# A two-layer kernel with time mixing, attention and routed experts: the first layer written out in four merged streams, its experts sparse, its time mixing relative to the running maximum

## The chip, the cores and the metric

The kernel runs on one core of a Trainium2 chip. The metric is the device time of one execution in microseconds, the median of the runs shown. Nothing but the core's own engines (TensorE, VectorE, ScalarE, GpSimd, SyncE) and its 16 DMA engines is involved.

## The reference

The input is x of 16 rows (a row is one batch entry) of 512 tokens with 128 channels. Each of the two layers computes `xn = layernorm(x)`, `s = first branch(xn)`, `g = silu(second branch(xn))` and hands on `x + s * g`. In the first layer s is time mixing, and the second branch is a dense path plus a sparse path:

```python
# time mixing (weights Wk, Wv, Wr, Wo), shifted by one token
xk = x * time_mix_k + xx * (1.0 - time_mix_k)        # xv, xr alike
def step(carry, kv):
    p, q, o = carry
    no = jnp.maximum(o, u + kt)
    A = jnp.exp(o - no); Bc = jnp.exp(u + kt - no)
    y = (A * p + Bc * vt) / (A * q + Bc)
    no2 = jnp.maximum(w + o, kt)
    A2 = jnp.exp(w + o - no2); B2 = jnp.exp(kt - no2)
    return ((A2 * p + B2 * vt, A2 * q + B2, no2), y)
rwkv = sr * wkv(time_decay, time_first, k, v)         # then @ Wo.T

# dense path: causal attention of 16 heads of 8 dims, then a gated unit of width 512
h = x + rmsnorm(o @ wo, attn_norm_w)
ffn = jax.nn.silu(h @ w1) * (h @ w3) @ w2
return h + rmsnorm(ffn, ff_norm_w)

# sparse path: top 2 of 8 experts of width 128
probs = jax.nn.softmax(xt @ router_w, axis=-1)
topw, topi = jax.lax.top_k(probs, K)
g = jax.nn.silu(jnp.einsum('td,edh->eth', xt, ew1)) * jnp.einsum('td,edh->eth', xt, ew3)
eo = jnp.einsum('eth,ehd->ted', g, ew2)
return rmsnorm(moe_out, moe_norm_w)
```

The second layer has attention of 8 heads and 16 experts with a capacity; the change leaves it as it is.

## The kernel before

`build` calls `build_layer` for the first layer and `second_layer` for the second. Each layer has one instruction list per engine; all engines run through the same ordered list of named steps, each executing its own part of a step, and semaphores join them.

The first layer (`build_layer`) works row by row. `plan_of` writes one period of the list by hand: a "front" list (normalise, transpose, router, queries and keys split in three bf16 parts, dense experts, the rows' score maxima) for row i+1 and a "back" list (exponentials, values, time mixing, output projection, feed-forward, result) for row i, merged by the weights of `PACE`, with the normalising of row i+2 as "next". `all_rows` runs that period in a loop over the rows. Front and back have three PSUM banks each, passed on in order (`Slot`). Queries and keys go to DRAM and come back as stacks of six copies (SyncE, step "stacks"), half the heads in the lower and half in the upper 64 partitions; each of two query stacks has zeros in the other half, so every score matmul uses all 128 partitions (lines 623 and 647). The causal mask is added by a matmul with the identity (lines 626 and 673). The maxima of the scores are taken on VectorE (line 1121), turned, sent through DRAM and enter the stacks as further rows. All 8 experts are computed for all tokens: gate and up (`project`, line 547), hidden times the token's weight, spread by a matmul with `pick`, and down into one bank (line 608). Time mixing is VectorE work: a scan for the running maximum (line 1175), four differences, exponentials, two scans, products and a reciprocal of 512 elements (line 1208); its shifted inputs are mixed on GpSimd (lines 930 to 932). The activations are Silu, Tanh and Exp.

The second layer (`second_layer`, from line 1374) writes out all rows: `side_by_side` merges attention of row r, the front of row r+2 with the maxima of row r+1, and an extra stream (routing in row 0, expert quads in rows 6 to 12, combinations in the last rows). Tokens are scattered to their experts' slots by 128 indirect DMAs on GpSimd (line 1848), experts run on quads of four tiles of 128 slots with weights loaded by tile, and results are gathered by indirect DMAs (line 1880).

## Time and profile before

| | us |
|---|---|
| median of 3 runs | 3005.28 (3002.48 to 3013.81) |
| the profiled execution, whole | 2995.46 |
| its span, first to last instruction | 2993.8 |
| TensorE busy | 2155.8 (72%) |
| VectorE busy | 1702.6 (57%) |
| ScalarE busy | 1137.9 (38%) |
| GpSimd busy | 633.6 (21%) |

The mean granted TensorE clock is 0.847 of full speed. A busy share is a mean over stages with different limits, so the stages are read one by one: windows give the busy time of each engine in a stretch, the waits say which engine stood still for which, the groups by line give the mean time of one instruction of a kind, and the timeline shows how far apart two instructions start. PE is TensorE's matmul side, PEld its weight load, DVE VectorE, ACT ScalarE, POOL GpSimd, SP SyncE. An f32 matmul appears as two records.

### The profile page before, as it was taken

The page shows a single profiled execution, that of the slowest core. Times are in us where ns is not written, and L with a number is a line of the kernel's source. Part 1 is how long each engine was busy: PE and PEld are TensorE (multiplying, and loading weights), DVE is VectorE, ACT ScalarE, POOL GpSimd, SP SyncE. Part 2 cuts the span into 40 slices and gives each one's busy share as a digit, 9 for nine tenths or more (in the row PEclk, how much of TensorE's full clock was granted, in tenths as well). Part 3 has the DMA queues.
Part 4 walks back from the last instruction along what each step waited for, and adds up shares of the span by engine and source line. Part 5 has one row for each costly group of instructions (what it writes and reads, how often), then busy time and mean ns, then how long its engine had stood idle before and what let it go on. Part 6 is the DMA issues. An engine that isn't in the chain of part 4 may idle for free. (4 is left out here: it accounts for less than half of the span.)

```text
span 2993.8 us, 39345 instructions
## 1 busy us (share of the span) xinstructions
PE 2155.8 (72%) x12572; PEld 1146.7 (38%) x12572; DVE 1702.6 (57%) x3407; ACT 1137.9 (38%) x2338; POOL 633.6 (21%) x787
## 2 busy tenths in 40 slices
PE   4778786777778677787867777787645875999653
PEld 1334343333333333343433333333333443767431
DVE  4655665565665556566655656655358652554463
ACT  1234151433415243341514334151433553555443
POOL 1101010110101011010101101010020675444576
PEclk9688898888978888897988888887767997999886
DMA  3010010101001010100101010010030224555443
GB/s 91 5 37 28 25 45 26 36 18 36 28 25 41 30 36 18 36 28 25 45 26 36 18 36 28 25 37 15 16 91 9 68 74 124 172 169 163 117 111 91
DMA packets 117861, 155.95 MB, mean 52 GB/s; under 512 B 14540, under 2 KB 96892, under 8 KB 114396
## 3 DMA queue, kind: packets, MB, share of 16 engines
q1 hardware_dynamic: 70768, 73.42, 7.9%
q0 software_dynamic: 23168, 63.99, 7.5%
q10 hardware_dynamic: 23772, 16.88, 1.8%
q8 instruction: 50, 0.82, 0.1%
q14 instruction: 103, 0.84, 0.1%
HBM read 100.56 MB, written 53.67 MB: 52 GB/s over the span
## 5 line engine op out<-in xcount | busy, mean ns | idle before, releaser
L1121 DVE TENSOR_REDUCE row_max<-front 128x1 f32<-128x512 f32 (+3 forms) x704 | 418.9, 637 | 238.0 <-PE front L626 236.7
L623 PE MATMUL front<-k_stack,q_stack 128*128 128x128 bf16 (+3 forms) x1024 | 265.7, 375 | 314.9 <-DVE row_max L1121 180.1
L866 ACT ACTIVATE probs<-back 128x512 f32<-128x512 f32 x640 | 347.4, 595 | 153.0 <-PE back L673 152.4
L647 PE MATMUL back<-q_stack,k_stack 128*128 128x512 bf16 (+3 forms) x1024 | 221.1, 334 | 120.2 <-ACT probs L866 90.1
L1947 DVE TENSOR_REDUCE row_max_second<-front_second 128x1 f32<-128x512 f32 (+3 forms) x352 | 204.4, 634 | 76.3 <-PE front_second L1632 74.8
L623 PEld LDWEIGHTS front<-k_stack,q_stack 128*128 128x128 bf16 x1024 | 73.8, 101 | 440.3 <-issue 289.2
L915 POOL TENSOR_SCALAR root_of<-ssum 128x4 f32<-128x4 f32 x48 | 11.2, 234 | 1051.1 <-ACT sq L846 1051.1
L1773 ACT ACTIVATE probs_second<-back_second 128x512 f32<-128x512 f32 x320 | 173.3, 593 | 128.7 <-PE back_second L1677 128.6
L823 ACT ACTIVATE hidden_f<-back 128x512 f32<-128x512 f32 x64 | 38.2, 597 | 408.7 <-PE back L547 408.7
L915 POOL TENSOR_SCALAR root_of<-meanvar 128x4 f32<-128x4 f32 x16 | 3.2, 198 | 885.0 <-DVE meanvar L1004 885.0
L647 PEld LDWEIGHTS back<-q_stack,k_stack 128*128 128x128 bf16 x1024 | 88.2, 104 | 251.1 <-issue 139.3
L1652 PE MATMUL back_second<-q_second,k_second 128*128 128x384 bf16 (+3 forms) x512 | 104.7, 321 | 76.0 <-ACT probs_second L1773 47.7
L687 PE MATMUL values_bank<-probs,v 128*32 128x512 f32 (+3 forms) x2048 | 152.7, 439 | 0.0
L1848 POOL DMA_INDIRECT expert_in<-normed_second,slot_id_second x128 | 123.4, 964 | 116.7 <-DVE expert_id_second L2038 75.1
L608 PE MATMUL experts_sum<-hidden_e,we_down 128*128 128x512 f32 x256 | 143.7, 644 | 1.3 <-DVE hidden_e L1111 1.3
L547 PE MATMUL back<-hT,w 128*128 128x512 f32 x256 | 142.9, 688 | 0.7 <-ACT hT L775 0.7
L626 PE MATMUL front<-future_key,identb 128*128 128x128 bf16 (+2 forms) x704 | 139.8, 291 | 0.0
L1629 PE MATMUL front_second<-k_second,q_second 112*128 112x128 bf16 (+3 forms) x512 | 105.5, 315 | 47.5 <-DVE row_max_second L1947 29.6
L547 PE MATMUL front<-xnT,we_gate 128*128 128x512 f32 x256 | 137.4, 619 | 0.0
L1880 POOL DMA_INDIRECT late_second<-expert_out,slot_id_second x128 | 126.6, 989 | 45.9 <-issue 40.1
L547 PE MATMUL front<-xnT,we_up 128*128 128x512 f32 x256 | 132.6, 600 | 3.4 <-DVE split_rest L1027 3.4
L775 ACT ACTIVATE hT<-back 128x512 f32<-128x512 f32 x16 | 9.6, 597 | 328.5 <-PE back L529 328.5
(289 smaller groups left out, 4162.2 us busy)
## 6 DMA issues: line engine op xcount, KB each, us to landing
normed_second<-in_moe_w POOLq DMA_DIRECT2D x144, 192.0 KB, 3.1
qk_scratch<-parts SPq DMA_DIRECT2D x32, 384.0 KB, 3.1
expert_in<-zeros ACTq DMA_DIRECT2D x16, 640.0 KB, 5.1
normed_second<-expert_in POOLq DMA_DIRECT2D x36, 256.0 KB, 3.7
expert_out<-late_second POOLq DMA_DIRECT2D x36, 256.0 KB, 2.8
q_stack<-qk_scratch SPq DMA_DIRECT2D x32, 192.0 KB
k_stack<-qk_scratch SPq DMA_DIRECT2D x32, 192.0 KB
...
```

The lines of the kernel that those rows point to most:

```text
L547: pe.matmul(slot.tile[0:rows, :], w, src, start=True, stop=True).then_inc(slot.full, 1)
L608: pe.matmul(SUM.tile[:], we_down[:, e, :], hidden_e[:, e % 2, :], start=(e == 0), stop=last)\
L623: pe.matmul(banks[half][:, c, 0:(i + 1) * P], Q[half][:, j0 + c, i * P:(i + 1) * P], K[:, j0 + c, 0:(i + 1) * P], start=(c == 0), stop=False)
L626: pe.matmul(banks[half][:, :, i * P:(i + 1) * P], identb[:], future_key[:].unsqueeze(1).to_broadcast([P, count, P]), start=False, stop=True)\
L647: pe.matmul(dst, K[:, j, kb * P:(kb + 1) * P], Q[half][:, j, kb * P:T], start=first, stop=False)
L687: mm = pe.matmul(OUT.tile[32 * c:32 * c + 32, kb * P:T], V[:, kb, 4 * g + c, :], src, start=(kb == 0), stop=(kb == 2), skip_group_check=True)
L866: act.activation(probs[:, g % 2, 2 * u + half, :], slot.tile[:], ACT.Exp).then_inc(slot.taken, 1)
L1121: dve.tensor_reduce(row_max[:, i, h0:h0 + heads], src[:, :, 0:(i + 1) * P], AX.X, ALU.max)\
L1773: act.activation(probs[:, g % 2, 2 * u + half, :], back[use].tile[:], ACT.Exp).then_inc(back[use].taken, 1)
L1848: pool.indirect_dma_start(out=xe_dram, out_offset=bass.IndirectOffsetOnAxis(slot_id[:, k, n:n + 1], 0), in_=xn[:, n, :], in_offset=None).t ...
L1880: pool.indirect_dma_start(out=y[:, r % 2, k, i * C:(i + 1) * C], out_offset=None, in_=eo_dram, in_offset=bass.IndirectOffsetOnAxis(slot_id ...
L1947: dve.tensor_reduce(row_max[:, i, h0:h0 + heads], src[:, :, 0:(i + 1) * P], AX.X, ALU.max)\
```

## The change

`build_layer`, `plan_of`, `merged`, `spread` and `Slot` go; `first_layer` takes their place, in the manner of `second_layer`. `first_plan` writes out all 16 rows and merges four streams by the costs of `FIRST_COST`: attention of row r; stacks and maxima of row r+1 with the front of row r+2; time mixing of row r followed by the tail (output projection, feed-forward) of row r-1; and an extra stream: routing in row 0, 34 expert quads in rows 3 to 8, two combinations a row in rows 9 to 15. `drained_in_time` moves a step forward where the four front banks would otherwise be full. Back has three banks, values one.

Experts are sparse without a capacity: all rows' normalised tokens are kept, scattered after row 0 by 128 indirect DMAs on GpSimd into slots sorted by expert, and gathered 8 DMAs a row. A normalised row is loaded and normalised a second time for attention. The dense path's result and the time-mixing branch go to DRAM and come back at the combination. SyncE loads the experts' weights by a value that it reads from `expert_id`.

Scores and maxima use 48 or 51 of 64 partitions, the two halves of the heads at partitions 0 and 64 in turn; the masks are two matmuls of 64 partitions, one of them narrower. There are two query and two key stacks in turn. Feed-forward down gives tokens by rows and needs no transposes. Time mixing subtracts the running maximum before each token from the key once; the four arguments are one tensor-scalar operation each, clipped at zero, and the products with the value run on GpSimd. Silu becomes Tanh and two VectorE operations. At the end SyncE clears the layer's semaphores.

```diff
-def plan_of(layer, heads, experts, ffn_units):
...
-                def project(use, w, src, rows=P):
-
-                    slot = slots[use]
-                    slot.claim(pe, row, use)
-                    pe.matmul(slot.tile[0:rows, :], w, src, start=True, stop=True).then_inc(slot.full, 1)
...
-                def expert_weight(e):
-                    if e == 0:
-                        front["weights"].drawn(pe, row, "weights")
-                    project(("weight", e), pick[:, e, :], weightT[:])
...
-                    for c in range(count):
-                        for half in range(2):
-                            pe.matmul(banks[half][:, c, 0:(i + 1) * P], Q[half][:, j0 + c, i * P:(i + 1) * P],
-                                      K[:, j0 + c, 0:(i + 1) * P], start=(c == 0), stop=False)
...
-                def shifted_mix():
-
-                    front["xnT"].drawn(pool, row, "xnT")
...
-                    link(dve.tensor_tensor_scan(o_now, w.to_broadcast([P, T]), k, NEG, ALU.add, ALU.max))
-                    dve.scalar_tensor_tensor(out=expo[:, 0, :], in0=o_before, scalar=w, in1=o_now,
-                                             op0=ALU.add, op1=ALU.subtract)
-                    dve.tensor_tensor(expo[:, 1, :], k, o_now, ALU.subtract).then_inc(expo_args, 1)
-                    link(dve.scalar_tensor_tensor(out=t1[:], in0=k, scalar=u, in1=o_before, op0=ALU.add, op1=ALU.max))
-                    dve.tensor_tensor(expo[:, 2, :], o_before, t1[:], ALU.subtract)
-                    dve.scalar_tensor_tensor(out=expo[:, 3, :], in0=k, scalar=u, in1=t1[:],
-                                             op0=ALU.add, op1=ALU.subtract).then_inc(expo_args, 1)
...
+    def front(r):
+        if r >= rows:
+            return []
+        return [("norm_row", r), ("row_T", r), rest, ("qk", r), ("split1", r), ("split2", r), rest, ("split3", r), ("keep", r)]
+
...
+    def time_mix(r):
+        if r >= rows:
+            return []
+        return [("mix", r, 0), ("mix", r, 1), rest, rest, ("rkvr", r, 0), ("mix", r, 2), ("state1", r), ("rkvr", r, 1), ("state2", r),
+                ("rkvr", r, 2), ("state3", r), rest, rest, ("state4", r), rest, rest, rest, ("state5", r), rest, ("s", r)]
+
+    def tail(r):
+        if r < 0:
+            return []
+        out = [("oproj", r), rest, rest, ("h", r), rest, rest, ("hT", r), rest]
+        out += [("ffn", r, f) for f in range(ffn_units)]
+        return out + [rest, ("ffn_down", r), rest, rest, ("pre", r)]
...
+    def experts(q0, q1):
+        out = [("ld", 0), ("ld", 1)] if q0 == 0 else []
+        for q in range(q0, q1):
+            out.append(("xe", q))
+            if q:
+                out.append(("dn", q - 1))
+            if q + 2 < quads:
+                out.append(("ld", q + 2))
+            out.append(("gu", q))
+            if q == quads - 1:
+                out.append(("dn", q))
+        return out
+
+    def combine(r0, r1):
+        out = []
+        for r in range(r0, r1):
+            out += [("gather", r), rest, rest, rest, ("combine1", r), ("combine2", r), rest, rest, ("combine3", r), rest, ("combine4", r)]
+        return out
...
+    order += merge(first, [*front(0), ("stacks", 0), *front(1), *maxima(0)])
+    routing = [("choose", 0, n) for n in range(3)] + [("choose", 1, 0), ("odds", 0), ("choose", 1, 1), ("choose", 1, 2)]
+    routing += [("rank", 0), ("odds", 1), ("rank", 1), ("choice_weights",)] + [("place", n) for n in range(4)]
+    quads_in, combined_from = range(3, 9), 9
+    for r in range(rows):
+        extra = routing if r == 0 else []
+        if r in quads_in:
+            n = r - quads_in[0]
+            extra = experts(quads * n // len(quads_in), quads * (n + 1) // len(quads_in))
+        elif r >= combined_from:
+            extra = combine(2 * (r - combined_from), 2 * (r - combined_from) + 2)
+        first = [("stacks", r + 1)] if r + 1 < rows else []
+        first += [*front(r + 2), *maxima(r + 1), *([rest] * 10)]
+        if r + 3 < rows:
+            first.append(("xr", r + 3))
+        order += merge(attention(r), first, time_mix(r) + tail(r - 1), extra)
+        if r == 0:
+            order += [("scatter", n) for n in range(rows)]
+    last, left = groups * rows - 1, 2 * (rows - combined_from)
+    order += [("turn", last - 1), ("values", last), *combine(left, left + 1), ("turn", last), ("attnT", rows - 1)]
+    order += merge(tail(rows - 1), combine(left + 1, rows - 1)) + combine(rows - 1, rows)
+    return order
+
+
...
+                    e = sp.value_load(expert_id[j % P:j % P + 1, j // P:j // P + 1], min_val=0, max_val=E - 1)
+                    sp.dma_start(wts[:, 4 * (q % 3) + t], moe_w[e]).then_inc(tile_loaded[q % 3], 16)
...
+            def max_unit(r, n):
+                q, k = Q[r % 2], K[r % 2]
+                if n == 0:
...
+                for c in range(heads):
+                    for half in range(2):
+                        rows = slice(64 * half, 64 * half + COPIES * D)
+                        pe.matmul(dst[half][:, c, 0:(i + 1) * P], q[rows, j0 + c, i * P:(i + 1) * P],
+                                  k[rows, j0 + c, 0:(i + 1) * P], start=(c == 0), stop=False)
+                for sub in range(2):
+                    for half in range(2):
+                        rows, key = slice(64 * half, 64 * half + 64), 64 * sub
+                        mm = pe.matmul(dst[half][:, :, i * P + key:(i + 1) * P], row_of[rows, sub, :],
+                                       future_key[rows, sub, key:P].unsqueeze(1).to_broadcast([64, heads, P - key]),
+                                       start=False, stop=(sub == 1))
+                        if sub:
+                            mm.then_inc(bank[half].full, 1)
...
+                    rows = slice(64 * half, 64 * half + COPIES * D + PARTS)
+                    pe.matmul(dst, k[rows, j, kb * P:(kb + 1) * P], q[rows, j, kb * P:T], start=first, stop=False)
...
+            def ffn_down(r):
+                use = ("ffn_down", r)
+                bank, ready = front[use], ("ffn_up", r, NF - 1)
+                front[ready].drawn(pe, ready)
+                for f in range(NF - 1):
+                    front[("ffn_up", r, f)].drawn(pe, ("ffn_up", r, f))
+                bank.claim(pe, use)
+                for i in range(NB):
+                    for f in range(NF):
+                        mm = pe.matmul(bank.tile[:, i * P:(i + 1) * P], hidden[:, f, i * P:(i + 1) * P], w2[:, f, :],
+                                       start=(f == 0), stop=(f == NF - 1))
...
+            def scatter(r):
+                if r == 0:
+                    pool.wait_ge(placed, 1)
+                    pool.wait_ge(slots_zeroed, 16 * (B // 2))
+                for n in range(NB * r, NB * r + NB):
+                    for k in range(2):
+                        pool.indirect_dma_start(out=xe_dram, out_offset=bass.IndirectOffsetOnAxis(slot_id[:, k, n:n + 1], 0),
+                                                in_=xn[:, n, :], in_offset=None).then_inc(scattered, 16)
+
+            def shifted_mix(r, n):
+                m = 3 * r + n
+                if n == 0:
+                    pool.wait_ge(setup_done, 1)
+                    front[("row_T", r)].drawn(pool, ("row_T", r))
+                if m >= 2:
+                    use = ("rkvr", (m - 2) // 3, (m - 2) % 3)
+                    front[use].filled(pool, use)
+                dst, row = mix[:, m % 2, :], xnT[:, r % 3, :]
+                pool.tensor_scalar(mix_part[:], row[:, 0:T], omix[:, n:n + 1], 0.0, ALU.mult, ALU.add)
+                link(pool.tensor_scalar(dst, row[:, 1:], cols[:, 2 + n:3 + n], 0.0, ALU.mult, ALU.add))
+                pool.tensor_tensor(dst, dst, mix_part[:], ALU.add).then_inc(mix_ready, 1)
...
+            def gather(r):
+                if r == 0:
+                    for n in range(2):
+                        pool.wait_ge(ye_stored[n], 16 * ((QUADS + 1 - n) // 2))
+                else:
+                    pool.wait_ge(out_ready, r)
+                for i in range(NB):
+                    for k in range(2):
+                        pool.indirect_dma_start(out=y[:, k, i * C:(i + 1) * C], out_offset=None, in_=eo_dram,
+                                                in_offset=bass.IndirectOffsetOnAxis(slot_id[:, k, NB * r + i:NB * r + i + 1], 0))\
+                            .then_inc(gathered, 16)
...
+            def state_arguments(r):
+                bank, use = front[("rkvr", r, 0)], ("rkvr", r, 0)
+                bank.filled(dve, use)
+                link(dve.tensor_tensor_scan(o_all[:, 1:], decay[:].to_broadcast([P, T]), bank.tile[:], NEG, ALU.add, ALU.max))
+                dve.tensor_tensor(k_rel[:], bank.tile[:], o_all[:, 0:T], ALU.subtract).then_inc(bank.taken, 1)
+                bank.drawn(dve, use)
+                if r >= 2:
+                    front[("ffn_down", r - 2)].filled(dve, ("ffn_down", r - 2))
+                dve.tensor_scalar(expo[:, 0, :], k_rel[:], decay[:], 0.0, ALU.subtract, ALU.min)
+                dve.tensor_scalar(expo[:, 1, :], k_rel[:], cols[:, 1:2], 0.0, ALU.add, ALU.min)
+                dve.tensor_scalar(expo[:, 2, :], k_rel[:], decay[:], 0.0, ALU.subtract, ALU.max)
+                dve.tensor_scalar(expo[:, 3, :], k_rel[:], cols[:, 1:2], 0.0, ALU.add, ALU.max).then_inc(expo_args, 1)
+                dve.wait_ge(expo_args, r + 1)
+
+            def state_sums(r):
+                dve.wait_ge(expo_ready, 2 * r + 2)
+                dve.tensor_tensor_scan(q_all[:, 1:], expo[:, 2, :], expo[:, 0, :], 0.0, ALU.mult, ALU.add)
+                dve.wait_ge(bv_ready, r + 1)
+                dve.tensor_tensor_scan(p_all[:, 1:], expo[:, 2, :], k_rel[:], 0.0, ALU.mult, ALU.add).then_inc(sums_ready, 1)
...
+            def denominator(r):
+                link(dve.tensor_tensor(expo[:, 2, :], expo[:, 3, :], q_all[:, 0:T], ALU.mult))
+                link(dve.tensor_tensor(expo[:, 2, :], expo[:, 2, :], expo[:, 1, :], ALU.add))
+                front[("rkvr", r, 2)].drawn(dve, ("rkvr", r, 2))
+                link(dve.scalar_tensor_tensor(out=er[:], in0=er[:], scalar=1.0, in1=expo[:, 2, :], op0=ALU.add, op1=ALU.mult))
+
+            def quotient(r):
+                link(dve.reciprocal(k_rel[:], er[:]))
+                dve.wait_ge(parts_summed, r + 1)
+                dve.tensor_tensor(rwkvT[:], rwkvT[:], k_rel[:], ALU.mult).then_inc(rwkv_ready, 1)
+                dve.wait_ge(rwkv_ready, r + 1)
...
+                dve.wait_ge(ffn_tanh, NF * r + f + 1)
+                dve.scalar_tensor_tensor(out=h, in0=h, scalar=1.0, in1=gate_bank.tile[:], op0=ALU.add, op1=ALU.mult)\
+                    .then_inc(gate_bank.taken, 1)
+                up.filled(dve, ("ffn_up", r, f))
+                gate_bank.drawn(dve, ("ffn_gate", r, f))
+                dve.scalar_tensor_tensor(out=h, in0=h, scalar=0.5, in1=up.tile[:], op0=ALU.mult, op1=ALU.mult).then_inc(up.taken, 1)
...
+        first_layer(nc, a, a["x"], between, xe0_dram, eo0_dram, xe_dram.rearrange("(b p r) c -> b p (r c)", b=B, p=P),
...
-        build_layer(nc, a, 0, a["x"], between, xe_dram.rearrange("(b p r) c -> b p (r c)", b=B, p=P),
```

## Rows read from the trace of the kernel before

**Rows 1.** Instructions of tile x_out, first layer: ns min/median/max, first and last start.
```profile
L1240 DVE SCALAR_TENSOR_TENSOR x_out<-gate,back x16: 686/687/689, 252.0 to 2181.1; 128x512 f32<-128x512 f32 x16
L885 ACTq DMA_DIRECT2D between<-x_out x16: 388/445/474, 253.6 to 2182.6; - x16
```

**Rows 2.** Windows: stretch, its length, busy PE, PEld, DVE, ACT, POOL, clock, DMA.
```profile
252.00:2181.00 1929.00, 1437.60 (x7384) 689.37 (x7384) 1126.29 (x2204) 707.03 (x1496) 197.76 (x242) 0.85 0.09 29
2344.80:2373.20 28.40, 22.86 (x206) 13.96 (x205) 15.89 (x32) 15.37 (x28) 21.69 (x23) 1.00 0.26 77
2582.90:2625.10 42.20, 38.75 (x348) 29.65 (x352) 22.74 (x42) 23.53 (x43) 18.41 (x30) 1.00 0.59 171
```

**Rows 3.** Waits from 450 to 2100 us: total us, times, longest us.
```profile
DVE row_max L1121 <- PE front L626: 180.4, 239, 6.1
PE front L623 <- DVE row_max L1121: 143.5, 195, 0.9
...
PE front L623 <- DMA q_stack<-in_no_max: 105.9, 13, 8.8
```

**Rows 4.** Timeline of TensorE at full clock: start us, us, what.
```profile
45.37 1.02 PE L547 MATMUL front<-xnT,we_gate 128*128 128x512 f32 x2
46.23 1.02 PE L547 MATMUL front<-xnT,we_up 128*128 128x512 f32 x2
...
2356.81 0.60 PE L1582 MATMUL back_second<-ident_second,attnU_second 128*128 128x128 f32 x4
2357.24 0.60 PE L1629 MATMUL front_second<-k_second,q_second 112*128 112x512 bf16 x2
2357.68 0.28 PE L1632 MATMUL front_second<-future_key_second,identb_second 128*128 128x128 bf16 x2
...
2363.08 2.36 PE L1697 MATMUL out_second<-probs_second,v_second 128*32 128x512 f32 x32
2365.37 0.50 PE L1629 MATMUL front_second<-k_second,q_second 112*128 112x384 bf16 x2
```

**Rows 5.** Groups by line, second layer's gate and up: busy us, mean ns, idle before.
```profile
L1723 PE MATMUL front_second<-normed_second 128*128 128x128 f32 x576 | 73.1, 281 | 0.7 <-ACT normed_second L1747 0.7
```

**Rows 6.** Groups by line of VectorE and GpSimd, first layer.
```profile
L1121 DVE TENSOR_REDUCE row_max<-front 128x1 f32<-128x512 f32 (+3 forms) x704 | 418.9, 637 | 238.0 <-PE front L626 236.7
L1208 DVE RECIPROCAL t<-expo 128x512 f32<-128x512 f32 x16 | 53.6, 3353 | 0.6
L1178 DVE TENSOR_TENSOR expo<-kv,o_all 128x512 f32<-128x512 f32 x16 | 22.6, 1415 | 0.0
L1180 DVE TENSOR_TENSOR expo<-o_all,t 128x512 f32<-128x512 f32 x16 | 11.1, 692 | 0.5
L1253 DVE COPY xn_kept<-xn 128x512 f32<-128x512 f32 x16 | 6.7, 419 | 0.0
...
L932 POOL TENSOR_TENSOR mix<-mix_b,mix_a 128x512 f32<-128x512 f32 x48 | 67.6, 1408 | 4.0
```

**Rows 7.** Groups by line of ScalarE, first layer.
```profile
L866 ACT ACTIVATE probs<-back 128x512 f32<-128x512 f32 x640 | 347.4, 595 | 153.0 <-PE back L673 152.4
...
L866 ACT ACT_TABLE_LOAD x16 | 20.5, 1283 | 2.9 <-issue 2.7
```

**Rows 8.** Timeline of GpSimd, second layer: first and last scatter, a weight load, a gather.
```profile
2329.10 1.24 POOL L1848 DMA_INDIRECT expert_in<-normed_second,slot_id_second  x1 [75.15 <-DVE expert_id_second L2038]
...
2493.09 0.95 POOL L1848 DMA_INDIRECT expert_in<-normed_second,slot_id_second  x1 [0.30 <-issue]
...
2498.29 0.54 POOL L1865 DMA_DIRECT2D normed_second<-in_moe_w  x1 [0.59 <-issue]
...
2859.43 0.94 POOL L1880 DMA_INDIRECT late_second<-expert_out,slot_id_second  x1 [0.30 <-issue]
```

**Rows 9.** Timeline, second layer: first exponentials on ScalarE, slowest routing step on VectorE.
```profile
2265.01 1.08 ACT L1773 ACTIVATE probs_second<-back_second 128x512 f32<-128x512 f32 x2 [3.67 <-PE back_second L1677]
...
2288.07 4.70 DVE L1986 TENSOR_TENSOR late_second<-late_second,top_second 128x1024 bf16<-128x1024 f32 x1
```

1857 lines of the change are left out of this document (874 added, 983 removed).

## The prediction

> **What bounds the kernel now.** I read the windows first, then the waits, then single instructions. The first layer's last output leaves at 2182.6 us; the second layer takes the last 811. The 15 row periods between the first and the last output last (2181.1 - 252.0) / 15 = 128.6 us [rows 1]. In that stretch TensorE is busy 1437.6 / 15 = 95.8 us a row, VectorE 75.1, ScalarE 47.1, GpSimd 13.2, at a granted clock of 0.85 [rows 2]: no engine is full. The waits say why: VectorE waits for the maxima's scores (180.4 us over 13 rows), TensorE waits for VectorE to empty the banks (143.5) and for the stacks that come back from DRAM (105.9, 8 a row) [rows 3]. The lists of front and back, three banks each, hand a row to and fro, and neither engine is covered by the other. So the row is TensorE's work times the stalls of its order, 128.6 / 95.8 = 1.34. The second layer, whose order is merged over rows, has 28.4 us for 22.9 of TensorE (1.24) in a row of attention alone, and 42.2 for 38.8 (1.09) where expert quads fill in [rows 2].
>
> **TensorE, part by part.** At the full clock two 512-column bf16 matmuls take 0.44 us up to the next start, 0.43 ns a column; a 512-column f32 matmul 0.86, four transposes 0.43, a group of values 2.3 [rows 4]. Counted so, a row before is: scores and maxima with masks 57,344 columns, 24.7; values 9.2; nine groups of transposes 3.9; 41 wide f32 matmuls (24 for the eight dense experts) 35.3; the eight weight rows 1.8; small projections 3.8. That is 79, or 93 at 0.85, against 95.8 measured, so the count can be trusted.
> Removed: 24 wide matmuls, 20.6 a row, and the weight rows. Added: 34 quads in rows 3 to 8, each with 12 matmuls of 73.1 / 288 = 0.254 as in the second layer [rows 5] and four transposes: 3.5, with gaps 3.7, so 21 in each of six rows.
> Scores and maxima now use half the array's rows: 65,536 columns, the two halves issued in turn. No row of the trace has two halves of rows side by side. The nearest is values, where four blocks of 32 columns share the array: 16 f32 matmuls of together 5120 columns in 2.3 us, where one after the other they would need 8.6 [rows 4]. I take it that the halves overlap as those quarters do: 14.1 us. If they don't: 28.2. Feed-forward down keeps its columns (16 x 0.254 = 4.1) and loses its transposes. A plain row is then 14.1 + values 9.2 + seven groups of transposes 3.0 + 13 wide f32 11.2 + 4.1 + three projections 2.8 + 0.4 = 44.8, at 0.85 52.7. With quads it is 65.8, and at 0.95 (the second layer has 1.00 there [rows 2]) 69.
> Each step from half to full array is a change of shape. The full-width matmul behind the values (128x32) starts before their modelled end, with no idle [rows 4]; so I take the change as free. The Trainium skill (TensorEngine Tiling (Array Packing), Key Properties) says that a change of tiling mode drains TensorE; no row here shows a gap for it, and what it would cost is rival three.
>
> **VectorE.** Maxima 418.9 / 16 = 26.2 [rows 6], unchanged. Splits 3.5, normalising 2.2. Time mixing: three scans 3.7, five two-input operations at 0.69, 3.4, the reciprocal 3.35 [rows 6], and four new tensor-scalar operations that the trace doesn't show at this size: between an SBUF copy (0.42) and a two-input operation (0.69) I take 0.5, as they have one input: 2.0; sum 12.5. Feed-forward 8 x 0.69 instead of 4 (Tanh takes the place of Silu), scalings 2.3. Together 52. GpSimd now does nine two-input operations a row and VectorE's meet them: a VectorE difference beside the mixing took 1.42 where its like takes 0.69 [rows 6]. Four such meetings, 3 us (bounds 0 and 13 x 0.73 = 9.5): 55. A quad adds 1.37, so 63 in rows 3 to 8; two combinations add 10, so 65 in rows 9 to 15. Gone: the dense experts' 21 passes of 0.69, 14, and the small routing steps of each row, which become one pass of 26 us in row 0 (half the second layer's size, whose slowest step takes 4.7 [rows 9]).
> ScalarE: 40 exponentials 347.4 / 16 = 21.7, all else 18, under 51 with quads; two table loads of 1.28 a row vanish [rows 7]. Hidden behind the other two.
>
> **GpSimd, the step that is moved.** A row keeps the 13.2 of now less a root and gains six two-input operations of 1.41 [rows 2, 6]: 20, hidden. But the 128 scatters are queued after row 0 and before row 1's mixing. The second layer's ran from 2329.10 to 2494.04, 1.26 each, 165 us [rows 8]; there GpSimd has no part in attention. Here one of TensorE's first steps of row 1 waits for the mixing behind them, and all engines execute the list in order: some 5 us are covered, 160 are lost. The gathers, 8 a row at 0.94 + 0.30 [rows 8], come twice in rows 9 to 15 and hold up mixing or roots by 10 us each, and ScalarE reaches the first weighing about 8 too early; part of that lies in the stall factor, I add 6 a row.
> SyncE: the stacks are loaded a row earlier (they were the 8 us wait, now covered), and it issues 34 x 4 expert weights. At 0.54 + 0.59 each (GpSimd's issue [rows 8]) a quad costs 5, 28 a row, and the stacks 8, of 80: hidden, since loads are two quads ahead. If that cover failed, the quad's 5 us would stand in each step.
>
> **The sum.** Up to the first exponential the second layer needs 2183 to 2265, 82 us [rows 1, 9]. Here there are twice the maxima (22 units; 11 more at about 1.5) and more set-up: 105 (95 to 115). Row 0: (52 - 8 + 26 + 3) x 1.16 = 85. Plain rows: 55 x 1.24 = 68 (60 at 1.09, 74 at 1.34). Row 1: 68 + 160. Row 2: 68. Rows 3 to 8: 69 x 1.16 (between 1.09 and 1.24, both engines being loaded) = 80, six 480. Rows 9 to 15: 65 x 1.24 + 6 = 86, seven 602. Drain: combination 14 alone 24 (gathers 10, landing, then 11 of short steps), the tail of row 15 about 32, combination 15 behind it 26, turns 2: 84. First layer: 105 + 85 + 228 + 68 + 480 + 602 + 84 = 1652. Clearing semaphores at its end isn't shown; the nearest is the 2.2 us before VectorE's first instruction, which hold nine increments: some 90 at most that price are 20, I take 5, low bound 0. Second layer unchanged: 811. Span 2468, with the 1.7 us around it 2470; the profiled execution was 0.33% under the median, so 2478.
>
> **Rivals.** *Two: the halves don't overlap.* For: unseen here. Against: quarters do. Plain TensorE 58.9 / 0.87 = 68, row 83; with quads 84 x 1.16 = 98; combining 90. First layer 105 + 90 + 243 + 83 + 588 + 630 + 84 = 1823: 2650. *Three: a change of array shape drains.* A pair of 512-column matmuls lasts 0.60, 0.16 beyond the next start [rows 4]; some 48 changes a plain row cost 8 us, 82 with quads 14. Plain row +7, quads +17, combining +3: +144, 2620. *Four: the mixed streams fill as the quads do in the second layer*, 1.09 everywhere and no extra at the gathers: plain 60, quads 75, combining 72; 97 + 80 + 220 + 60 + 450 + 504 + 75 = 1486: 2312. For it: more streams to choose from. Against: two engines near equal. *Five: slower.* Four front banks serve maxima (two a unit), feed-forward, mixing and quads alike; if TensorE always waits for VectorE to empty them and the reverse, a row is their sum: 108, with quads 132, combining 134: 105 + 126 + 268 + 108 + 792 + 938 + 84 = 2421, in all 3250. It decides from a mean row of (2995 - 1.7 - 816 - 105 - 84 - 160) / 16 = 114 us. Against: 95.8 + 75.1 overlap in 128.6 even now.
>
> **Chances.** Forecast 0.52 (own range 2390 to 2570), two 0.16, three 0.08, four 0.17, five 0.05, and 0.02 for ending near the old time. The range takes in two, three and most of four: 2300 to 2700. About 0.5% is what a measurement of this kernel can tell from no change: faster 0.93, same 0.01, slower 0.06.
>
> **What would show it.** A hole of about 160 us in TensorE, VectorE and ScalarE behind row 0 with GpSimd scattering (right: the moved step; absent: four). Score pairs starting within a few ns of each other (two falls) or one behind the other. Gaps at each change of shape (three). Rows of 68, 80 and 86 us by the output of the turned attention; VectorE at 75 to 80% in them. ScalarE's table loads gone. What would make it wrong are above all the stall factors, each percent of which is 12 us, and the first 105 us.

## The result

The changed kernel takes 2796.26 us, the median of 4 runs (2793.74 to 2801.51), against 3005.38 before: 0.930 of the time, 95% interval 0.928 to 0.9325. The forecast was 2478, its range 2300 to 2700. The sign was right, the size was not: 209 us were gained where 527 were forecast.

The profiled execution took 2794.89 us, its span is 2793.2 at a mean granted clock of 0.784 (0.847 before). The windows of the changed kernel, in the columns of [rows 2]; a row runs from its first exponential to that of the next: row 0, row 1, row 2, rows 3 to 8 (quads), of these rows 4 to 7, rows 9 to 15 (combinations), of these rows 10 to 13, and the drain.

```profile
128.90:217.60 88.70, 51.50 (x438) 26.17 (x438) 65.93 (x102) 32.93 (x60) 10.80 (x10) 0.67 0.09 31
217.60:457.50 239.90, 61.01 (x538) 33.39 (x538) 51.84 (x88) 38.13 (x82) 140.98 (x148) 0.61 0.14 49
457.50:545.50 88.00, 60.62 (x538) 33.40 (x538) 50.47 (x88) 38.25 (x82) 17.53 (x20) 0.79 0.11 37
545.50:1193.40 647.90, 477.14 (x4180) 320.04 (x4180) 350.39 (x596) 285.27 (x588) 133.85 (x146) 0.85 0.32 99
668.00:1084.20 416.20, 320.39 (x2797) 214.31 (x2798) 234.79 (x398) 190.46 (x393) 88.34 (x98) 0.87 0.34 104
1193.40:1903.20 709.80, 442.45 (x3592) 238.87 (x3592) 394.36 (x731) 298.02 (x732) 256.55 (x275) 0.75 0.23 72
1299.40:1709.10 409.70, 263.28 (x2152) 143.31 (x2152) 238.63 (x448) 175.55 (x429) 143.38 (x157) 0.75 0.25 76
1903.20:1982.00 78.80, 21.20 (x100) 12.07 (x100) 18.74 (x44) 12.84 (x49) 22.16 (x26) 0.63 0.21 63
```

Laid beside the terms of the forecast's sum, in us:

| | forecast | measured | difference |
|---|---|---|---|
| up to the first exponential | 105 | 128.9 | +24 |
| row 0 | 85 | 88.7 | +4 |
| row 1, with the scatters | 228 | 239.9 | +12 |
| row 2 | 68 | 88.0 | +20 |
| rows 3 to 8 | 480 | 647.9 | +168 |
| rows 9 to 15 | 602 | 709.8 | +108 |
| drain | 84 | 78.8 | -5 |
| the rest: clearing and second layer | 816 | 811.2 | -5 |
| span | 2468 | 2793.2 | +325 |

So the error is no single event. Nearly all of it lies in rows 2 to 15: 20 us in row 2, 28 in each row with quads, 15 in each with combinations. What TensorE waited for up to 1982 us, in the columns of [rows 3]:

```profile
PE front_first L511 <- POOL mix_first L909: 178.0, 11, 158.7
PE front_first L559 <- DMA k_first<-qk_first: 145.9, 14, 26.7
PE front_first L559 <- DVE row_max_first L1026: 119.9, 88, 4.9
PE back_first L587 <- ACT probs_first L772: 96.1, 88, 2.8
...
PE front_first L505 <- DMA normed_first<-in_moe_w: 29.8, 1, 29.8
```

Three things are to be seen. The longest single wait, 158.7, is the one that the forecast had, for time mixing behind the scatters. The second, the load of the stacks, it had called covered; [rows 3] had 105.9 us for it before. The third and the fourth are many short waits, 88 each, for VectorE to empty a front bank and for ScalarE to empty a back bank.

Two readings of the timeline. The stall behind the scatters, first scatter on GpSimd, then the first instructions of TensorE and VectorE behind it (start, us, what, idle before):

```profile
214.12 1.20 POOL L895 DMA_INDIRECT expert_in<-normed_first,slot_id_first  x1 [37.68 <-DVE expert_id_first L1110]
...
381.30 2.07 PE L511 MATMUL front_first<-mix_first,rk_first 128*128 128x512 f32 x2 [158.67 <-POOL mix_first L909]
...
383.41 1.22 DVE L1127 TENSOR_TENSOR_SCAN o_all_first<-decay_first,front_first 128x512 f32<-128x512 f32 x1 [160.16 <-PE front_first L511]
```

And TensorE at the full clock, two stretches: a unit of maxima (one step's share of the score maxima) in two halves of the array's rows, and full-width matmuls (each f32 one is two records) followed by such a half. In the second stretch the line of two records is the end of the line of three before it:

```profile
1444.29 0.39 PE L559 MATMUL front_first<-k_first,q_first 48*128 48x512 bf16 x2 [1.70 <-DVE row_max_first L1026]
1444.50 0.26 PE L564 MATMUL front_first<-future_key_first,row_of_first 64*128 64x128 bf16 x4
1444.59 0.39 PE L587 MATMUL back_first<-q_first,k_first 51*128 51x512 bf16 x2
...
1485.19 1.45 PE L511 MATMUL front_first<-hT_first,w_first 128*128 128x512 f32 x3
1485.62 1.02 PE L511 MATMUL front_first<-hT_first,w_first 128*128 128x512 f32 x2
1486.57 0.23 PE L559 MATMUL front_first<-k_first,q_first 48*128 48x128 bf16 x2
```

The unit has 704 columns in each half; from its first start to the next unit's pass 0.30 us, what 704 columns need at 0.43 ns. Both halves together take the time of one: in this kernel's trace four pairs of five start 0 to 7 ns apart, the others 16 to 40. In the second stretch the full-width records start 0.43 apart (1485.19, 1485.62, so 1486.05), but the half-height one only 0.52 behind the last of them. A change of shape is not free: 0.095 us, as the trace's medians have it for transposes too (0.205 instead of 0.11), and some 0.09 in the other direction.

### The profile page after: what moved, and what is told of

It is laid out like the page before. It is cut to its first block and busy times, and to the rows that moved or that the text cites. A ratio compares the mean times of both kernels' runs of the same rounds, so it can differ in the third digit from the quotient of the medians.

```text
span 2793.2 us, 40628 instructions
## 1 busy us (share of the span) xinstructions
PE 1731.5 (62%) x14232; PEld 1093.1 (39%) x14232; DVE 1427.6 (51%) x2776; ACT 1117.2 (40%) x2408; POOL 1017.3 (36%) x1174
## 3 DMA queue, kind: packets, MB, share of 16 engines
q0 software_dynamic: 34080, 89.70, 10.6%
## 5 line engine op out<-in xcount | busy, mean ns | idle before, releaser
L772 ACT ACTIVATE probs_first<-back_first 128x512 f32<-128x512 f32 x640 | 347.7, 597 | 512.8 <-PE back_first L615 508.8
L1026 DVE TENSOR_REDUCE row_max_first<-front_first 128x1 f32<-128x512 f32 (+3 forms) x704 | 410.5, 634 | 272.3 <-PE front_first L564 266.2
L559 PE MATMUL front_first<-k_first,q_first 48*128 48x128 bf16 (+3 forms) x1024 | 161.5, 362 | 302.6 <-DMA k_first<-qk_first 145.9
L587 PE MATMUL back_first<-q_first,k_first 51*128 51x512 bf16 (+3 forms) x1024 | 148.6, 351 | 101.6 <-ACT probs_first L772 96.1
L953 POOL DMA_INDIRECT late_first<-expert_out,slot_id_first x128 | 124.6, 973 | 151.7 <-DVE late_first L1226 111.9
L641 PE MATMUL out_first<-probs_first,v_first 128*32 128x512 f32 (+3 forms) x2048 | 176.1, 490 | 0.1
L895 POOL DMA_INDIRECT expert_in<-normed_first,slot_id_first x128 | 122.9, 960 | 79.2 <-issue 41.5
L1823 POOL DMA_INDIRECT late_second<-expert_out,slot_id_second x128 | 125.1, 977 | 44.8 <-issue 40.3
L511 PE MATMUL front_first<-hT_first,w_first 128*128 128x512 f32 x256 | 137.7, 666 | 1.7 <-ACT hT_first L725 1.4
L942 POOL DMA_DIRECT2D expert_out<-late_first x34 | 27.2, 799 | 271.1 <-ACT late_first L725 262.6
L511 PE MATMUL front_first<-mix_first,rk_first 128*128 128x512 f32 x32 | 27.0, 939 | 158.8 <-POOL mix_first L909 158.7
L564 PE MATMUL front_first<-future_key_first,row_of_first 64*128 64x128 bf16 (+3 forms) x1408 | 122.9, 257 | 0.0
L615 PE MATMUL back_first<-past_query_first,row_of_first 64*128 64x128 bf16 (+2 forms) x1280 | 116.0, 261 | 0.0
```

Of the source, the lines that this page charges most:

```text
L511: pe.matmul(bank.tile[:], w, src, start=True, stop=True).then_inc(bank.full, 1)
L559: pe.matmul(dst[half][:, c, 0:(i + 1) * P], q[rows, j0 + c, i * P:(i + 1) * P], k[rows, j0 + c, 0:(i + 1) * P], start=(c == 0), stop=False)
L587: pe.matmul(dst, k[rows, j, kb * P:(kb + 1) * P], q[rows, j, kb * P:T], start=first, stop=False)
L641: mm = pe.matmul(bank.tile[32 * c:32 * c + 32, kb * P:T], V[:, kb, 4 * (g % G) + c, :], src, start=(kb == 0), stop=(kb == 2), skip_group_c ...
L772: act.activation(probs[:, (5 * g + u) % UNITS, half, :], back[use].tile[:], ACT.Exp).then_inc(back[use].taken, 1)
L1026: dve.tensor_reduce(row_max[:, i, h0:h0 + heads], src[:, :, 0:(i + 1) * P], AX.X, ALU.max)\
```

## The experiments

Two means are used throughout, the row with quads (rows 4 to 7) and the row with combinations (rows 10 to 13), each a window from first exponential to first exponential divided by four. They come from the one profiled execution of a kernel; the five executions of e3_both, on which most comparisons rest, lie 16 us apart, a microsecond a row, and the profiled one is 13 us under their median. So a difference under 1 us a row says nothing.

| kernel | median us | of before (interval) | quad row | combining row |
|---|---|---|---|---|
| the change | 2796.3 | 0.930 (0.928 to 0.9325) | 104.1 | 102.4 |
| e1_spread | 2692.3 | 0.895 (0.892 to 0.898) | 98.3 | 98.2 |
| e2_scatter | 2676.9 | 0.890 (0.887 to 0.893) | 104.1 | 102.0 |
| e3_both | 2586.6 | 0.8605 (0.858 to 0.8635) | 98.4 | 96.4 |
| e4_latemax | 2736.1 | 0.910 (0.907 to 0.913) | 98.8 | 99.1 |
| p_dve | 2694.0 | 0.894 (0.891 to 0.897) | 105.9 | 105.3 |
| p_pe | 2719.5 | 0.903 (0.900 to 0.905) | 107.9 | 105.4 |
| p_act | 2596.6 | 0.862 (0.857 to 0.867) | 99.6 | 99.0 |
| front3 | 2795.5 | 0.928 (0.925 to 0.931) | 116.3 | 110.7 |
| front5 | 2543.6 | 0.845 (0.843 to 0.847) | 95.8 | 93.2 |
| g_gap | 2579.8 | 0.856 (0.853 to 0.859) | 98.5 | 95.5 |
| free | 2570.0 | 0.852 (0.849 to 0.855) | 99.0 | 93.9 |
| best | 2589.5 | 0.858 (0.855 to 0.862) | 98.0 | 95.7 |

**The stacks' load (e1_spread).** In the changed kernel the stacks for row r+1 lie in the buffer that row r-1 used, so their transfers are issued only when row r-1's last exponentials have their scores: at the start of row r, in whose first third they are needed. They then take 25 us. Row 2 of the changed kernel, SyncE's queue and TensorE's first unit of maxima:

```profile
456.38 3.79 SPq L440 DMA_DIRECT2D q_first<-qk_first  x6
460.21 3.74 SPq L440 DMA_DIRECT2D k_first<-qk_first  x6
...
481.87 0.61 PE L559 MATMUL front_first<-k_first,q_first 48*128 48x512 bf16 x2 [9.27 <-DMA k_first<-qk_first]
```

and the window in the middle of it, whose last columns are the share of the 16 DMA engines and GB/s:

```profile
464.00:472.00 8.00, 8.00 (x62) 3.81 (x62) 6.36 (x9) 4.85 (x9) 2.63 (x3) 0.95 0.20 78
```

A share of 0.20 is 3.2 engines of 16, and the pieces of 8 KB follow one another in three trains, 0.31 us apart in each, and from 470.6 us on in two. Three is the outer dimension of the longest of these transfers (three copies, then two, then one). The Trainium skill (DMA: Bandwidth & Descriptors, "Why a DMA increments its semaphore by 16 and not by 1") says what sets this: the slowest dimension that is not 1 on each side decides how many engines a transfer uses, the largest number up to 16 that divides both sides' dimensions. The three trains of the trace agree with it. The edit turns the order of the rows inside a run of copies, for queries and keys alike, which leaves their product as it is:

```diff
-src = src.rearrange("s (d j) t -> s d (j t)", d=D)
+src = src.rearrange("s (d j) t -> d s (j t)", d=D)
 if not step and n > 1:
-    src = src.to_broadcast([n, D, J * T])
+    src = src.to_broadcast([D, n, J * T])
```

> One edit to the changed kernel: the copies that make up the stacks of queries and keys (12 transfers a row) take their eight channels as the outer dimension instead of the three, two or one copies; same bytes, same 8 KB pieces. In the changed kernel the stacks of a row are issued at its start and land about 28 us later, some three pieces under way at a time, and TensorE stands 7 to 10 us a row for them (17.6 us ahead of the first row). Theory A (few DMA engines carry these transfers, and the wait lies on the path): they land within 15 us, the wait falls under 2 us a row, 14 rows gain 8 each and the start 13: 2796 - 125 = about 2670 us. Rival B (the wait only covers for another one: a row's length is set by VectorE and the four front banks): the wait goes, others grow by as much, 2770 to 2800 us. Rival C (the transfers are slow for their 8 KB pieces, not for the number of engines): landing and time unchanged, 2790 to 2800.

Row 2 again, in this kernel:

```profile
441.88 3.83 SPq L440 DMA_DIRECT2D q_first<-qk_first  x6
445.75 3.80 SPq L440 DMA_DIRECT2D k_first<-qk_first  x6
...
458.02 0.39 PE L559 MATMUL front_first<-k_first,q_first 48*128 48x512 bf16 x2
```

```profile
449.00:454.00 5.00, 5.00 (x37) 1.77 (x40) 4.26 (x6) 2.25 (x4) 2.64 (x3) 0.86 0.47 152
```

The share is 0.47, 7.5 engines; the last piece starts 12.4 us after the first issue (24.7 in the changed kernel), and the first maxima wait no more. TensorE's waits of this kernel, up to the drain's end:

```profile
PE back_first L587 <- ACT probs_first L772: 121.2, 97, 5.3
...
PE front_first L559 <- DMA k_first<-qk_first: 21.4, 2, 15.6
```

The wait for the stacks falls from 145.9 to 21.4 us in all, and the kernel gains 104 us: 13 ahead of the first exponential, 8.6 in row 2, 5.8 a quad row, 4.2 a combining row. Theory A holds in the main and C is refuted; a part of what A expected (8 a row) went to other waits, as B said: the one for ScalarE to empty a back bank grew from 96.1 to 121.2.

**The scatters (e2_scatter, e3_both).** They are taken out of the block behind row 0 and merged as a fourth stream into rows 1 and 2, where no other one runs:

```diff
-        if r == 0:
-            order += [("scatter", n) for n in range(rows)]
+        if r == 1:
+            extra = [step for n in range(18) for step in (("scatter", n), rest)]
+        if r == 2:
+            extra = [step for n in range(18, 32) for step in (("scatter", n), rest)] + [rest] * 4
```

> One edit to the changed kernel: the 128 scatters are no longer queued in one block behind row 0, but in 32 steps of four merged into rows 1 and 2 (18 in row 1, 14 in row 2). In the changed kernel TensorE stands 158.7 us and VectorE 160.2 in row 1 behind that block. Theory A (the hole is the queue of GpSimd alone): the hole goes; GpSimd has 92 + 20 us in row 1 and 71 + 20 in row 2, so the rows take some 110 and 100 instead of 240 and 88: 2796 - 118 = about 2680 us. Rival B (each step of four, 5 us, in front of mixing and roots stalls all engines in turn): rows 1 and 2 keep 130 to 150 us each, 2750 to 2770.

Rows 1 and 2 of e2_scatter:

```profile
219.50:318.10 98.60, 63.48 (x538) 34.87 (x538) 51.22 (x88) 38.35 (x82) 78.61 (x80) 0.75 0.22 74
318.10:424.70 106.60, 62.98 (x538) 34.44 (x538) 52.33 (x88) 38.27 (x81) 83.17 (x85) 0.74 0.21 72
```

GpSimd is busy 79 and 83 us in them, and they last 98.6 and 106.6 instead of 239.9 and 88.0: 123 us less, and 119 in the medians. The hole was the queue of GpSimd; theory A holds, B doesn't. The scatters aren't free now either: both rows together are 29 us longer than two of the plain row's 88.0.

> Both edits, the stacks' outer dimension and the scatters merged into rows 1 and 2. If the two losses are separate: the gains add up, about 2670 + 2680 - 2796 = 2555 us. If rows 1 and 2 are set by GpSimd once the scatters are in them, the stacks bring nothing there: 2570 to 2580. If the gain of one is only a wait that the other takes over: no better than the better of the two.

Both together bring 209.7 us, where 104 and 119 make 223. The second clause comes nearest, though its 2570 to 2580 is 7 us short of the median: rows 1 and 2, now filled by GpSimd, last 100.1 and 106.8 with the faster stacks too. The two means of e3_both, on which the runs below rest:

```profile
519.70:913.20 393.50, 316.08 (x2797) 211.86 (x2798) 236.24 (x398) 189.88 (x393) 91.89 (x98) 0.89 0.38 110
1111.40:1497.00 385.60, 256.63 (x2152) 141.73 (x2152) 239.32 (x448) 175.51 (x429) 148.05 (x157) 0.78 0.29 81
```

**Covering the stacks instead (e4_latemax).** On the kernel of the change, with its slow transfers:

```diff
-first += [*front(r + 2), *maxima(r + 1), *([rest] * 10)]
+first += [*front(r + 2), *([rest] * 7), *maxima(r + 1), *([rest] * 3)]
```

> One edit to the changed kernel: of the ten places kept free behind the maxima of the next row, seven stand in front of them, so that the first maxima come later in the list, when the stacks have landed; the transfers stay as they are. Theory A (any other work could cover the 28 us of the stacks): TensorE's wait for them falls from 7 to 10 us a row to under 3, and the rows shorten by 4 to 8: 2690 to 2740 us. Rival B (the maxima then crowd the end of the row, and the next row's first exponential waits for their transposing and two transfers): the same time moves there, 2790 to 2830.

TensorE's wait for the stacks falls from 145.9 to 27.2 us, and the one that rival B named appears, where the kernel of the change has 5.1 us, once:

```profile
PE back_first L587 <- DMA q_first<-max_first: 51.1, 16, 5.4
...
PE front_first L559 <- DMA k_first<-qk_first: 27.2, 2, 17.2
```

It costs less than it saves: 60 us are gained, the least that A's range allowed. Shortening the transfer brought 104, moving the work around it 60.

**What a microsecond of each engine costs a row (p_dve, p_pe, p_act).** With stacks and scatters mended the rows still last 98.4 and 96.4 us, where the forecast had 80 and 86 and TensorE is busy 79 and 64, VectorE 59 and 60. So each engine was given work that gives no other engine any:

```diff
 p_dve, in VectorE's unit of maxima, for one half of two:
+dve.tensor_reduce(spare[:, i, h0:h0 + heads], src[:, :, 0:(i + 1) * P], AX.X, ALU.max)
 p_pe, in each wide projection:
+pe.matmul(bank.tile[:], w, src, start=True, stop=True)
 pe.matmul(bank.tile[:], w, src, start=True, stop=True).then_inc(bank.full, 1)
 p_act, one half of the exponentials in four pieces:
+for n in range(1 if half else 4):
+    part = slice(0, 512) if half else slice(n * P, n * P + P)
```

> What a microsecond of VectorE costs a row, in the kernel with both edits (stacks' outer dimension, scatters merged into rows 1 and 2): half of the 44 maxima of a row are reduced twice, 22 x 0.58 = 12.8 us more VectorE a row, nothing else changed. With both edits a row has, by its first exponential, 98 us with quads (rows 4 to 7; TensorE busy 79, VectorE 59) and 96 with combinations (rows 10 to 13; 64 and 60). Theory A, as the forecast assumed (the fuller engine sets the row, times a factor): the quad rows, where TensorE is fuller, grow by under 4, the combining rows by 0 to 4 as well since VectorE has 60 of 96. Theory B (the engines hand work to and fro, and each stands on the path in its turn): both kinds grow by 6 to 13. In all 2585 + 30 to 60 for A, + 90 to 200 for B.

```profile
548.80:972.40 423.60, 325.85 (x2798) 215.57 (x2799) 282.17 (x486) 190.08 (x394) 91.52 (x98) 0.85 0.35 102
1189.10:1610.10 421.00, 274.40 (x2152) 145.65 (x2152) 286.30 (x536) 175.96 (x429) 147.21 (x157) 0.74 0.27 74
```

VectorE has 11.5 us more in a quad row (282.17 / 4 - 236.24 / 4) and 11.7 in a combining row; the rows grow by 7.5 and 8.9. A microsecond of VectorE costs 0.65 and 0.75, although it is idle for 37 to 39 us of every row.

> What a microsecond of TensorE costs a row, in the kernel with both edits: the 13 wide f32 projections of a row are each issued twice into their bank, 13 x 0.86 = 11.2 us more at the full clock, nothing else changed. Theory A (the fuller engine sets the row): the quad rows, where TensorE is busy 79 of 98, grow by 9 to 13, the combining rows (64 of 96) by under 4. Theory B (each engine stands on the path in its turn): both kinds grow by 5 to 10. Theory D (the granted clock, 0.89 and 0.78, is what TensorE pays for standing idle): with more work the clock rises, and the rows grow by less than the added time, under 5 in the combining rows. In all 2585 + 60 to 100 for A, + 80 to 160 for B, + 30 to 80 for D.

```profile
545.60:977.00 431.40, 358.61 (x2901) 228.15 (x2902) 234.23 (x398) 191.46 (x394) 90.69 (x98) 0.90 0.34 100
1196.00:1617.70 421.70, 308.70 (x2256) 161.89 (x2256) 245.26 (x448) 176.37 (x428) 148.29 (x157) 0.79 0.26 74
```

TensorE has 10.6 and 13.0 us more, the rows grow by 9.5 and 9.0: 0.89 and 0.69 a microsecond. The granted clock rises by 0.01 only (0.89 to 0.90, 0.78 to 0.79), so theory D explains little. Theory B holds, for both kinds of row and both engines. A had the quad rows of p_pe right (9 to 13), but not the combining rows (under 4), and neither kind in p_dve: it is refuted.

Two reservations. The profiled execution of e3_both is a fast one; by the medians, 107 and 133 us over 16 rows, a microsecond costs 0.58 on VectorE and 0.70 on TensorE. And the added work stands inside the time that a front bank is held, so it prices the engine together with the bank. By the estimate in the expectation of free, below (17 us of a bank's time for 2.7 us a row), the bank's part of each growth is about 2 us; no run separates the two.

> What a microsecond of ScalarE costs a row, in the kernel with both edits: 20 of the 40 exponentials of a row are issued in four pieces of 128 columns (0.2 to 0.4 us each instead of 0.54 for all), some 6 to 20 us more ScalarE a row (the profile will tell), nothing else changed. ScalarE is busy 44 to 48 of 96 to 98 us. Theory A: nothing, 2575 to 2600 us. Theory B (each engine stands on the path in its turn): rows grow by 0.3 to 0.6 of what is added, 2630 to 2770.

The four pieces cost less than was expected: ScalarE has 3.5 and 3.6 us more, and the rows grow by 1.2 and 2.6 (0.3 and 0.7 a microsecond). With 10 us in the medians, whose intervals overlap, this run is too weak to tell A from B.

**The front banks (front3, front5).** One bank fewer, and one more, which is taken from the values:

```diff
 front3
-emptied_by, 4)
+emptied_by, 3)
-front, back, out = ring("front", 4), ring("back", 3), ring("out", 1)
+front, back, out = ring("front", 3), ring("back", 3), ring("out", 1)
 front5
-emptied_by, 4)
+emptied_by, 5)
-front, back, out = ring("front", 4), ring("back", 3), ring("out", 1)
+front, back = ring("front", 5), ring("back", 3)
+out = back
-"values": [("out", step)],
+"values": [("back", step)],
```

> The kernel with both edits and three front banks instead of four (the plan's order adjusted to it by its own rule, one bank left unused). Theory C (the front banks, shared by maxima, feed-forward, mixing and quads, set how far TensorE may run ahead of VectorE, and with that the row): the rows grow by 8 to 25 us, 2710 to 2980 in all. If four banks are more than the order can use: under 3 a row, 2580 to 2620.

```profile
568.00:1033.10 465.10, 343.74 (x2797) 223.84 (x2798) 243.28 (x398) 191.40 (x393) 90.52 (x98) 0.83 0.32 93
1268.10:1710.80 442.70, 284.32 (x2152) 148.60 (x2152) 242.62 (x448) 176.27 (x429) 147.27 (x157) 0.72 0.25 71
```

The same work, and rows of 116.3 and 110.7 us: one bank fewer costs 17.9 and 14.3 a row, 209 us in all, as much as the two edits had brought. The order of the list is hardly touched: worked out from the kernels, front5 has the steps of e3_both in the same order, and in front3 `drained_in_time` moves 14 of 2261 places, all in rows with quads. So in the combining rows it is the bank alone that costs 14.3. That TensorE mostly waits for banks, e3_both shows: in rows 10 to 13 it is idle for 129 us, of which the three longest waits

```profile
PE front_first L561 <- DVE row_max_first L1028: 45.3, 25, 4.7
PE back_first L589 <- ACT probs_first L774: 41.6, 25, 5.3
PE front_first L561 <- DVE tok_first L1164: 14.1, 4, 3.7
```

make 101, each for VectorE or ScalarE to empty a bank (lines 561 and 589 are the score matmuls that need them).

> The kernel with both edits and five front banks: the bank of its own that the values had is given to the front, and the values take one of the three back banks in their turn (the plan's order adjusted to five by its own rule). One front bank fewer cost 14 to 18 us a row. Theory C (the front banks decide how far TensorE runs ahead of VectorE): one more gives back 5 to 10 us a row where TensorE waits 11 us a row for the maxima to empty banks, less what the exponentials pay for sharing theirs with the values (2.4 us four times a row, of which ScalarE's exponentials have at most half to wait): rows 2 to 8 us shorter, 2587 - 30 to 120, about 2510. If the fifth bank brings nothing, or the back banks take it away: 2580 to 2680.

```profile
513.80:897.00 383.20, 317.56 (x2797) 211.56 (x2798) 235.32 (x398) 189.82 (x393) 91.95 (x98) 0.88 0.39 113
1089.60:1462.30 372.70, 254.93 (x2152) 142.08 (x2152) 238.39 (x448) 176.37 (x428) 147.25 (x157) 0.79 0.29 84
```

One more gives back 2.6 and 3.2 us a row, and 43 us in all. The step from three to four was worth 4.5 to 7 times that of four to five, in which the values share the exponentials' banks. At 2543.6 us this is the fastest kernel of the study, 0.91 of the change's time.

**Taking single waits away (g_gap, free, best).** If the rows are made of hand-overs, a wait named by the profile should be hard to cash in. g_gap puts seven free places behind the gathers instead of three:

```diff
-out += [("gather", r), rest, rest, rest, ("combine1", r),
+out += [("gather", r), *([rest] * 7), ("combine1", r),
```

> The kernel with both edits, and between the gathers of a combination and its first step seven free places in the list instead of three; nothing else. With both edits VectorE stands 10 us a combining row (40.9 us in rows 10 to 13) behind ScalarE's weighing, which waits for the gathers. If VectorE's in-order wait is part of what the row pays, as the run with doubled maxima says (some 0.7 us a row for each of VectorE): that wait falls under 3, and the combining rows go from 96.4 to 89 to 92 us; 2587 - 30 to 50 in all. If other work moves into the same wait: rows at 95 to 97, 2580 to 2595.

VectorE's wait for the weighing in rows 10 to 13, e3_both first,

```profile
DVE late_first L1207 <- ACT late_first L852: 40.9, 8, 6.1
```

then g_gap, with the one that took its place (10.9 us in e3_both):

```profile
DVE late_first L1207 <- ACT late_first L852: 28.0, 4, 7.9
DVE tok_first L1164 <- POOL rms_first L932: 20.8, 4, 5.8
```

13 us of one wait went and 10 came back in another; the rows gain 0.9, and the intervals of the two ratios overlap: no gain is shown.

free copies two products out of their front banks at once (the order of the list stays the same):

```diff
-front[use].filled(act, use)
-sum_squares(n, lambda i: front[use].tile[:, i * P:(i + 1) * P], squares[n])
+draw(front[use], use, dst[:].rearrange("p i c -> p (i c)"))
+front[use].drawn(act, use)
+sum_squares(n, lambda i: dst[:, i, :], squares[n])
```

> The kernel with both edits, and two front banks given back sooner: ScalarE copies attention's projection and the feed-forward's down product to SBUF at once (0.6 us each) and squares the copy; the bank used to be kept until VectorE's scaling, 8 to 9 us later, behind squares and root. Theory C (front banks decide: a whole bank taken away cost 14 to 18 us a row): 17 us of a bank's time in a row of 97 come back, 0.17 x 16 = 2.7 us a row less the price of the copies, 1.2 x 0.5: rows 2 shorter, 2587 - 30 = about 2555. If not: 2580 to 2610.

```profile
526.30:922.30 396.00, 318.14 (x2797) 211.43 (x2798) 236.08 (x398) 195.71 (x401) 92.31 (x98) 0.88 0.38 109
1118.70:1494.30 375.60, 253.88 (x2152) 140.67 (x2152) 238.46 (x448) 181.71 (x436) 147.20 (x157) 0.77 0.29 83
```

The medians are 17 us apart, and the intervals of the two ratios don't meet, so something is gained, half of what theory C gave. Where can't be read from these windows: the profiled execution is the slowest of free's four (2580.9), that of e3_both the fastest of its five (2573.4). The combining rows are 2.5 us shorter even so, the size that theory C gave; the 0.6 more in the quad rows are within the noise.

best holds both and three more: the loads of the first two quads at the end of row 2, a free place behind normalising a row of x, and 20 scatter steps instead of 18 in row 1:

```diff
-return [("norm_row", r), ("row_T", r), rest, ("qk", r),
+return [("norm_row", r), rest, ("row_T", r), rest, ("qk", r),
-out = [("ld", 0), ("ld", 1)] if q0 == 0 else []
+out = []
-extra = [step for n in range(18, 32) for step in (("scatter", n), rest)] + [rest] * 4
+extra = [step for n in range(20, 32) for step in (("scatter", n), rest)] + [rest] * 4 + [("ld", 0), ("ld", 1)]
```

> All that the runs point to, on the kernel with both edits: the gathers' free places, the banks given back sooner, a free place between normalising a row of x and turning it (TensorE stands 3 to 4 us a row for ScalarE there), and the first two quads' loads issued at the end of row 2 instead of the head of row 3 (row 3 takes 111 us where rows 4 to 7 take 98). If each is a wait on the path: quad rows 98 to 93, combining rows 96 to 88, row 3 at 98: 2587 - 110 = about 2475 us. If the hand-over of banks takes most of it back: 2520 to 2560.

It misses: 2589.5, no better than e3_both and 20 us behind free. Row 3 falls from 111.1 to 108.2 only, although TensorE's wait for the first weights falls from 18.9 to 6.4 us. In the combining rows a new wait stands: VectorE for the third part of the split,

```profile
DVE parts_first L1023 <- ACT parts_first L765: 27.5, 4, 7.3
```

which isn't among the seven longest waits of e3_both in these rows (the last of them is 6.9). Rows 1 and 2 take 106.0 and 112.8 us where free has 101.3 and 109.4, 8 of the 14 us by which its profiled execution is the longer. Which of the edits took the gain of free away wasn't tried.

## Why the prediction missed

By its own steps, in their order.

*TensorE's work: nearly right.* Counted were 65.8 us at full clock in a quad row. Measured are 80.1 us busy (320.39 / 4) at a clock of 0.867, some 69.4. The 3.6 more are the changes of shape: 46 in a quad row, 37 of them with no idle time ahead, at 0.095. In a combining row, 65.8 us at 0.754 are some 49.6 where 44.8 were counted, and 25 such changes are 2.4 of the difference. "I take the change as free" was the step that failed there, in a small way. The Trainium skill (TensorEngine Tiling (Array Packing), Key Properties) says that a change of tiling mode drains TensorE; the trace agrees, with the 0.095 us. Rival three, which took the changes as dear, was right in kind and four times too dear: 14 us a quad row against 3.5.

*The halves: right*, so rival two is out: four pairs of five start within 7 ns, the others within 40.

*The clock: mis-sized.* 0.95 was taken for quad rows and 0.85 for the others; 0.867 and 0.754 were granted. With the clock the 69 us of TensorE in a quad row became 76 (65.8 / 0.867), with the shape changes 80, 11 more than forecast, in rows that came out 24 longer. How much of the 24 these 11 make wasn't tried.

*VectorE, ScalarE, GpSimd: right in kind, VectorE a little high.* VectorE 50.5, 58.7 and 59.7 us in plain, quad and combining rows (55, 63, 65 taken; the meetings with GpSimd were dearer than alone for two instructions of row 1, 1.49 for 0.48 and 2.23 for 1.20, and for none of row 11); ScalarE under 48 (51); GpSimd 22 and 36 (20, and 20 more for two sets of gathers). The table loads, two a row before, are down to one in all, at 8.2 us.

*The scatters: right.* 160 us were charged to row 1; TensorE stood 158.7 and VectorE 160.2, and taking the block away brought 119 (the two rows then carry GpSimd's work).

*SyncE: wrong.* "the stacks are loaded a row earlier (they were the 8 us wait, now covered)" is the first large step that failed. Two stacks are enough to load one while the other is used, but not a row earlier: the buffer comes free only as the row begins, and 25 us of transfer don't fit in front of the maxima. It was a wait of known length in [rows 3], 8 a row, and what was missing was the question which instruction releases its issue. Worth 104 us by e1_spread; of the 24 us that the start took too long it explains 13. The other 11 weren't tried.

*The first quad: left out.* That "loads are two quads ahead" doesn't hold for the first: TensorE stood 29.8 us for its weights, and row 3 lasted 122.5 us, 18 more than rows 4 to 7. The wait itself seems to be the smaller part of this excess: from e3_both to best 12.5 us of it went, and row 3 gained 2.9. The rest stays open.

*The stall factor: the main failure.* The forecast took the fuller engine of a row and multiplied it by 1.16 or 1.24, from two rows of the second layer. With the stacks mended, the rows still last 98.4 / 79.0 = 1.25 of TensorE's time with quads and 96.4 / 59.8 = 1.61 of VectorE's with combinations, where TensorE, with 64.2, is even the fuller one (1.50). The sign that the forecast had named, VectorE at 75 to 80%, is missing: it is busy for 56 and 58% of the changed kernel's rows. In the rows from which the factors came one engine is full and VectorE has 15.9 of 28.4 or 22.7 of 42.2 [rows 2]; here two are loaded, and the factor doesn't carry over. The runs with added work show that neither engine alone sets the row: a microsecond costs 0.7 to 0.9 on TensorE and 0.65 to 0.75 on VectorE. By these prices alone a quad row would be 0.89 x 79 + 0.65 x 59 = 109 and a combining row 0.69 x 64 + 0.75 x 60 = 89, 11 above and 7 below the 98 and 96 measured: prices at the margin, not a law, but nearer than the fuller engine. And front3, with the waits of e3_both, shows through what they are tied to one another: the banks.

That is rival five's mechanism, "Four front banks serve maxima (two a unit), feed-forward, mixing and quads alike", put at 0.05 because "95.8 + 75.1 overlap in 128.6 even now". Its cause is borne out, its size isn't: the engines don't run one after the other, they overlap by about as much as before. (Its 134 for a combining row isn't the sum of its terms either: 53 and 65, with 6 for the gathers, are 124.) Before, a row was 0.75 of the sum of both busy times (128.6 of 170.9); in the changed kernel it is 0.75 with quads (104.1 of 80.1 + 58.7) and 0.82 with combinations (102.4 of 65.8 + 59.7), in e3_both 0.71 and 0.78. The row that was to be replaced had shown the ratio, and by 0.75 the forecast's own busy times, 69 + 63 and 53 + 65, would have been 99 and 88 us a row instead of 80 and 86. This is hindsight: no run tested the ratio as a rule, the second layer's rows in [rows 2] have 0.73 and 0.69, and it moves with the banks, 0.79 and 0.84 in front3, 0.69 and 0.76 in front5. What a bank is worth with the order as it is, front3 shows; what another order would be worth stays open: the runs on single waits show only that a wait taken away is mostly taken up by another.

The range went with it. Its upper end took in rivals two and three and stopped short of what came: every row a fifth to a third longer, by a factor in the forecast's own case and by no rival as a whole.
